# All spreads of logs on GpSimd, the sixth tile turned later, and two tiles of the last stage's weights loaded ahead, in a fused transformer and state-space kernel

### Which function is being tuned?

```python
x = x + attention(layernorm(x))
x = x + ffn(layernorm(x))
x = x + ssm(layernorm(x))
x = x + ffn(layernorm(x))

def ssm(h):                        # 16 heads of 64, 16 states, SiLU after a 4-tap convolution
    gate, xBC, dt = split(h @ W_in)
    x, B, C = split(silu(conv(xBC)))
    dt = softplus(dt + dt_bias); dA = exp(-dt * exp(A_log))
    state = state * dA + (dt * x) outer B      # for each token in turn
    y = state @ C + D_skip * x
    y = y * silu(gate)
    return rmsnorm(y) * norm_w @ W_out

def ffn(h):
    return (silu(h @ gate_w.T * gate_s) * (h @ up_w.T * up_s)) @ down_w.T * down_s
```

### What was edited?

Every high half is spread by GpSimd, just before the low half, and `spread_high` of ScalarE is gone. In a block's first phase ScalarE takes the SiLU of tile 6 before the copy of tile 8, TensorE turns tile 6 behind one more gate projection, and the first segment comes behind another. The weights' buffer `stage` lives through the whole kernel; in the state-space stage it holds `bc`, `c_rows`, `bc_tok`, `cb` and `growing`, and in the last block, once their last readers are done, the first two tiles of the last stage's weights are fetched into it, so that stage starts with `loaded=2`.

```diff
@@ build_ssm, buffers
-        bc = sb("bc", [P, BLOCK])
-        c_rows = sb("c_rows", [P, BLOCK])
+        room = shared[:, :, :].rearrange("p k n -> p (k n)")
+        bc, c_rows = room[:, 0:BLOCK], room[:, BLOCK:2 * BLOCK]
-        bc_tok = sb("bc_tok", [P, J, P])
+        bc_tok = room[:, 2 * BLOCK:3 * BLOCK].rearrange("p (j c) -> p j c", c=P)
-        cb = sb("cb", [P, J, P])
+        cb = room[:, 3 * BLOCK:4 * BLOCK].rearrange("p (j c) -> p j c", c=P)
-        growing = sb("growing", [P, 2, PART * P])
+        growing = room[:, 4 * BLOCK:6 * BLOCK].rearrange("p (k n) -> p k n", k=2)
@@ sync
+                        if c == TILES - 2:
+                            sp.wait_ge(tail_b_made, TILES + PRIME)
+                            sp.wait_ge(grown_c_made, TILES + PRIME)
+                            sp.wait_ge(mix_made, PARTS * TILES + PRIME)
+                            sp.wait_ge(across_done, TILES + PRIME)
+                            sp.wait_ge(state_decayed, TILES + PRIME)
+                            for n in range(2):
+                                sp.dma_start(shared[:, n, :], w_next[n]).then_inc(next_in[n], 16)
                         store(c, k)
@@ gpsimd, spread_la
-                    if q == 0 and p < FIRST_SPREADS:
-                        pool.tensor_tensor(
-                            spread[0][:, :, :], upto[:, :].unsqueeze(1).to_broadcast([P, PART, P]),
-                            la_hi[:, q, p * PART:(p + 1) * PART].bitcast(F32).unsqueeze(2).to_broadcast([P, PART, P]),
-                            ALU.mult).then_inc(first_spread, 1)
+                    pool.tensor_tensor(
+                        spread[0][:, :, :], upto[:, :].unsqueeze(1).to_broadcast([P, PART, P]),
+                        la_hi[:, q, p * PART:(p + 1) * PART].bitcast(F32).unsqueeze(2).to_broadcast([P, PART, P]),
+                        ALU.mult).then_inc(high_spread, 1)
@@ scalar
-                def spread_high(b, q, p):
-                    ...
-                    for k in range(PART):
-                        h = p * PART + k
-                        last = act.activation(spread[0][:, k, :], upto[:, :], ACT.Copy,
-                                              scale=la_hi[:, q, h:h + 1].bitcast(F32))
-                    last.then_inc(high_spread, 1)
-                             (fill, 7), (fill, 8), (silu, 6), (store_tok, 6), (silu, 7), (open_gate, (2, 1)),
-                             (silu, 8), (open_gate, (3, 0)), (store_tok, 7), (open_gate, (3, 1)), (store_tok, 8)]
+                             (fill, 7), (silu, 6), (fill, 8), (open_gate, (2, 1)), (silu, 7), (store_tok, 6),
+                             (open_gate, (3, 0)), (silu, 8), (store_tok, 7), (open_gate, (3, 1)), (store_tok, 8)]
-                    spread_high(b, 0, 3)
                     seg_to_mix(b, 0, 3)
                     for q in range(J - 1):
-                        spread_high(b, q + 1, 0)
-                        if q:
-                            seg_to_mix(b, q + 1, 0)
-                            spread_high(b, q + 1, 1)
-                        else:
-                            spread_high(b, q + 1, 1)
-                            seg_to_mix(b, q + 1, 0)
+                        seg_to_mix(b, q + 1, 0)
                         seg_to_mix(b, q + 1, 1)
-                        spread_high(b, q + 1, 2)
                         square_y(b, q)
                         seg_to_mix(b, q + 1, 2)
-                        spread_high(b, q + 1, 3)
                         high_y(b, q)
@@ tensor
                     convolved(b, 7)
                     convolved(b, 8)
+                    gate_half(b, 2, 1)
                     rows(b, 6)
-                    gate_half(b, 2, 1)
-                    segment(b, 0, 0)
                     decays(b)
                     gate_half(b, 3, 0)
+                    segment(b, 0, 0)
                     rows(b, 7)
@@ build_program
-        build_ssm(nc, new_sem, after[1], after[2], w_ssm, conv, per_head, norm_w, ident, neg_half, x_next)
+        build_ssm(nc, new_sem, after[1], after[2], w_ssm, conv, per_head, norm_w, ident, neg_half, x_next,
+                  w_ffn, stage)
         build_ffn(nc, new_sem, "f2", after[2], out, w_ffn, ffn_scales, down_scale, ident, neg_half,
-                  low_any, stage=None, loaded=0, x_next=x_next, is_last=True)
+                  low_any, stage=stage, loaded=2, x_next=x_next, is_last=True)
```

More of the change, by code:

```diff
@@ L1188, in _, with build_ssm @@
                 either(whole)
-def build_ssm(nc, new_sem, x_in, x_out, w_all, conv, per_head, norm_w, ident, neg_half, x_next):
+def build_ssm(nc, new_sem, x_in, x_out, w_all, conv, per_head, norm_w, ident, neg_half, x_next, w_next, shared):
     T, C = x_in.shape
@@ L1234, in build_ssm @@
     gates = [(0, 0), (1, 0), (0, 1), (1, 1), (2, 0), (2, 1), (3, 0), (3, 1)]
-    FIRST_SPREADS = 3
     order = [("conv", 0), ("conv", 1), ("gate", 0, 0), ("conv", 2), ("gate", 1, 0), ("conv", 3), ("cb", 0),
@@ L1360, in build_ssm @@
         high_spread = sem("high_spread")
-        first_spread = sem("first_spread")
         grow_done = sem("grow_done")
@@ L1391, in build_ssm @@
         y_stored = [sem(f"y_stored{k}") for k in range(2)]
+        next_in = [sem(f"next_in{k}") for k in range(2)]
         def prime(engine, name):
@@ L1470, in _ @@
                 for k in range(2):
+                    sp.wait_ge(next_in[k], 16)
                     sp.wait_ge(y_stored[k], 16 * BLOCKS * J // 2)
@@ L1630, in open_gate @@
                                    proj[at[("gate",) + use] % 2][:, :], ACT.Silu).then_inc(gate_made, 1)
-                def spread_high(b, q, p):
-                    act.wait_ge(la_made, b + 1)
-                    act.wait_ge(seg_done, J * PARTS * b + PARTS * q + p + PRIME)
-                    for k in range(PART):
-                        h = p * PART + k
-                        last = act.activation(spread[0][:, k, :], upto[:, :], ACT.Copy,
-                                              scale=la_hi[:, q, h:h + 1].bitcast(F32))
-                    last.then_inc(high_spread, 1)
                 def seg_to_mix(b, q, p):
@@ L2058, in segment @@
                     pe.wait_ge(spread_made, J * PARTS * b + i + 1)
[L2059 to L2062, removed]
+                    pe.wait_ge(high_spread, J * PARTS * b + i + 1)
                     if i < 2:
@@ L2265, in _ @@
                 dve.memset(neg_half[:, :], -0.5)
+        stage = ctx.enter_context(nc.sbuf_tensor("stage", [P, 2, w_ffn.shape[2]], F32))
         with ExitStack() as passing:
@@ L2273, in own_sem @@
                 return own[-1]
-            stage = passing.enter_context(nc.sbuf_tensor("stage", [P, 2, w_ffn.shape[2]], F32))
             with ExitStack() as attention:
```

### What did one profiled run look like?

One profiled execution on the slowest core, in us unless ns is written; L12 is line 12 of the kernel. 1 busy time (PEld: TensorE's weight loads), 2 busy tenths in 40 slices (PEclk: granted clock), 3 DMA queues, 4 the chain that ended last, 5 costly groups with the idle time before them and its releaser, 6 DMA issues. The chain is left out here.

```text
span 1858.1 us, 26524 instructions
## 1 busy us (share of the span) xinstructions
PE 1716.1 (92%) x9912; PEld 1189.7 (64%) x9912; DVE 1280.1 (69%) x1367; ACT 1039.7 (56%) x1662; POOL 492.1 (26%) x336
## 2 busy tenths in 40 slices
PE   6878899999999998799999689999999999899998
PEld 5753333444444444588887467877878777688886
DVE  5869999999999998443443776677667766243343
ACT  4468998899888875342222545545445554432221
POOL 5653211111001110450110635135034043540110
PEclk9989999999999999899999797999999998899999
DMA  3872231122411300421110500100101100521110
GB/s 109 230 227 64 51 84 46 47 52 76 124 30 35 95 10 29 142 86 68 68 54 15 184 15 7 52 1 24 46 1 35 35 7 30 196 77 46 68 46 23
DMA packets 62218, 122.39 MB, mean 66 GB/s; under 512 B 10896, under 2 KB 11024, under 8 KB 61968
## 3 DMA queue, kind: packets, MB, share of 16 engines
q1 hardware_dynamic: 62096, 120.73, 21.5%
HBM read 93.19 MB, written 27.39 MB: 65 GB/s over the span
## 5 line engine op out<-in xcount | busy, mean ns | idle before, releaser
L691 DVE TENSOR_TENSOR at_sums<-at_sums,at_probs 128x2048 f32<-128x2048 f32 x224 | 541.3, 2416 | 21.2 <-DVE at_sums L691 0.9
L657 ACT ACTIVATE at_probs<-at_lg 128x1024 f32<-128x1024 f32 x431 | 419.5, 1038 | 52.5 <-PE at_lg L773 45.5
L773 PE MATMUL at_lg<-q_stack,k_stack 128*128 128x512 f32 x1024 | 306.6, 419 | 36.6 <-ACT at_probs L657 25.4
L773 PEld LDWEIGHTS at_lg<-q_stack,k_stack 128*128 128x128 f32 x1024 | 175.9, 190 | 211.4 <-ACT at_probs L657 145.6
L1136 PE MATMUL f_gu_ps<-f_u_hi,f_gu_hi 128*128 128x512 f32 x704 | 280.7, 399 | 8.0 <-ACT f_gu_hi L1014 5.2
L1136 PE MATMUL f_gu_ps<-f_u_lo,f_gu_hi 128*128 128x512 f32 x704 | 280.4, 398 | 0.0
L784 PE MATMUL at_pv<-at_probs,v_all 128*32 128x512 f32 x2048 | 246.0, 598 | 0.0
L1075 DVE SCALAR_TENSOR_TENSOR f_h<-f_gu_ps,f_scale,f_act_g 128x512 f32<-128x512 f32 x88 | 66.0, 750 | 206.0 <-ACT f_act_g L1023 205.8
L1023 ACT ACTIVATE f_act_g<-f_gu_ps,f_scale 128x512 f32<-128x512 f32 x88 | 60.5, 688 | 208.4 <-PE f_gu_ps L1136 208.2
L606 POOL TENSOR_TENSOR at_enc<-at_pv_sb,at_inverse 128x512 f32<-128x512 f32 x15 | 41.1, 2741 | 467.1 <-DMA at_inverse<-den_inverse 467.1
L1136 PEld LDWEIGHTS f_gu_ps<-f_u_hi,f_gu_hi 128*128 128x128 f32 x704 | 133.8, 190 | 41.8 <-issue 7.4
(11 more groups left out here) (226 smaller groups left out, 3030.7 us busy)
## 6 DMA issues: line engine op xcount, KB each, us to landing
q_stack<-qk_turned SPq DMA_DIRECT2D x64, 256.0 KB, 5.8
stage<-w_ffn SPq DMA_DIRECT2D x11, 768.0 KB, 7.9
f_stage<-w_ffn SPq DMA_DIRECT2D x11, 512.0 KB, 3.8
qk_turned<-qkv_rot_hi SPq DMA_DIRECT2D x4, 1280.0 KB, 4.9
qk_turned<-qkv_rot_lo SPq DMA_DIRECT2D x4, 1280.0 KB, 8.7
stage<-w_ffn SPq DMA_DIRECT2D x9, 512.0 KB, 3.8
qkv_x<-x SPq DMA_DIRECT2D x16, 256.0 KB, 4.6
k_stack<-qk_turned SPq DMA_DIRECT2D x16, 256.0 KB, 5.5
```

The lines of the kernel that those rows point to most:

```text
L657: act.activation(wide, lg[:, low:high + 1, :].rearrange("p h t -> p (h t)"), ACT.Exp, scale=SCALE).then_inc(exp_done, 1)
L691: dve.tensor_tensor(acc[:, :], first, probs[:, k % RING, :], ALU.add).then_inc(added, 1)
L773: last = pe.matmul(lg[:, bank, :], k_stack[:, u % KV_HEADS, s * P:(s + 1) * P], q_stack[u % 2][:, 2 * half + h, :], start=True, stop=True)
```

### How fast was the old version?

| what | before |
|---|---|
| median of 3 runs | 1859.14 us (1857.06 to 1859.48) |
| time of the profiled execution | 1860.19 us |
| its span | 1858.1 us |
| mean granted TensorE clock | 0.961 |
| TensorE matmul busy | 1716.1 us (92%) |
| VectorE busy | 1280.1 us (69%) |
| ScalarE busy | 1039.7 us (56%) |
| GpSimd busy | 492.1 us (26%) |
| state-space stage in the span | about 1030 to 1587 us |
| last feed-forward stage | from about 1588 us to the end |

### What was predicted before the run?

TensorE was taken to limit the state-space stage; -6 us (later turn), +6.5 us (spreads on GpSimd) and -1 us (early weights) sum to about zero, so 1858 us, no change, range 1850 to 1866 us.

### What happened to the run time?

Slower: a run takes 1.6% more time than it did.

| what | before | after |
|---|---|---|
| median of 3 runs | 1859.14 us | 1890.85 us (1888.38 to 1891.7) |
| ratio after to before | | 1.0159, interval 1.0139 to 1.018 |
| span of the profiled execution | 1858.1 us | 1889.1 us |
| mean granted TensorE clock | 0.961 | 0.948 |
| TensorE matmul busy | 1716.1 us | 1740.8 us |

The account below looks back on a forecast made before the run.

Parts of the forecast that it names:

- the second pass: High spreads on GpSimd, in series behind each segment: 1.6 us a block, +6.5 us over four blocks.
- the clock: TensorE's slow phase in each block's first tile: no loss in the sum, stretched only in the slower case.
- the limit of the stage: State-space stage: TensorE's waits are short and few; changes elsewhere count only where they open or close one.
- its way to a slower time: First-tile waits stretch TensorE's slow phase, GpSimd slows VectorE: 2.5 us more a block, 1868 us; slower by over 0.2%: 0.27.
- The ground given for it: Third block: low spread took 1.49 us, TensorE's segment began 0.13 us after it ended, so GpSimd sets that start.
- The later turn of the sixth tile: Each block's wait for that tile's SiLU goes: 1.3 us four times and 1 us more for the first block, -6 us.
- The weights loaded early: Last stage's start: 0.6 us comes back from loaded weights, with the earlier clock 1 us: -1 us.
- an earlier clock: Last stage's start: raises the 0.6 us from loaded weights to 1 us.
- ScalarE's time set free: ScalarE, no longer making the high spreads: the time set free lies off the path.

### Why was the prediction wrong?

The forecast was no change, 1858 us within 1850 to 1866; measured were 1890.85 us against 1859.14 us, 31.7 us slower. The main cause: moving all high spreads to GpSimd put two passes behind every segment, TensorE's wait for them rose from 4.0 to 18.3 us, and TensorE then ran long stretches at half clock. With the high spreads put back on ScalarE, and the two other parts kept, the kernel took 0.9991 of the time before; with the spreads moved alone it took 1.0178. Of the 30.5 us by which the state-space stage grew, 23.5 us are the same 3752 matmuls taking longer, and the other 7 us are idle time of TensorE (6.7 us if only waits over 0.15 us are counted). The sum of the forecast failed in two terms: the second pass was priced too low (2), and the clock, the larger one, was put at nothing (3).

1. The forecast took TensorE as the limit of the stage, so that a change counts only where it opens or closes one of its waits. Right as a place to look. But it was used as a price, and a wait here costs more than its length.

2. The price of the second pass, the first step that failed: the forecast had 1.4 us at the last part of a block's first tile, kept 0.9 us of it as lost, and took 0.5 us for the next two segments together and 0.1 us for each later tile, 1.6 us a block and 6.5 us in all. The first number was near: in the third block that segment came 1.36 us later behind the products ahead of it, and TensorE waited there 1.18 us in each of the last three blocks. The ground given for it was weaker: before the change the segment began as the eight products ahead of it ended, with no idle time, so GpSimd's pass did not set its start alone; the two only ended together. The later waits were priced far too low, without GpSimd's list being added up. A pass takes 1.04 us alone and 1.48 or 2.02 us beside VectorE, so that a tile's passes with GpSimd's other work fill 13 us without a gap (1406.85 to 1419.84 us), nearly the 15 to 17 us that TensorE took for a tile before the change. Waits of 0.59, 0.60 and 0.88 us follow in the second and third tiles of the third block. In the last three blocks the waits for spreads were 10.8 us where the forecast had 4.8 us.

   The Trainium skill, "SBUF — State Buffer", section "SBUF: two separate sides", says that of a GpSimd instruction and a VectorE one with two inputs in SBUF the one that starts first has their common port for the whole instruction, and the other is blocked. The trace agrees: GpSimd's passes take 1.04 us alone and 1.48 or 2.02 us beside VectorE's instructions such as the weighing of the decays, which itself takes 0.69 us alone and 1.52 us beside them.

3. The clock, left out of the sum, the second step that failed and the larger one. The forecast mentioned it in its way to a slower time, with 2.5 us a block, 10 us in all together with a slower VectorE; that gave 1868 us, 9 of the 31.7 us. It saw the slow phase of a block's first tile stretched, and that happened, from 6.8 to 13.7 us in the third block; it did not see the new slow stretches in the later tiles. By the mean granted clock of the whole program half speed costs up to 25.8 us more than before (1889.1 us x 0.052 against 1858.1 us x 0.039), while all idle time of TensorE in the stage grew by 6.7 us. Behind the third segment of the third block the clock was 0.77, 1.00, 1.00, 0.95 in four stretches of 15 us before and 0.67, 0.84, 0.69, 0.89 after. Three measurements show that the waits bring most of this on. Sixty matmuls that compute nothing, put into the waits of the changed kernel, took it from 1.0159 to 1.0084 of the time before, though they are 14 us of work. A second buffer for the high half, which takes one pass out from behind the segment and leaves GpSimd's work as it is, gave 1.0068; its idle time was that of the kernel before (33.2 against 32.6 us), and the rest was clock, most of it behind a wait of 1.84 us for VectorE in each of three blocks. With the second buffer, and seven such matmuls in each block ahead of those products, the ratio was 1.0005 (0.999 to 1.002): nothing of the loss can be measured any more, with all spreads still on GpSimd. Not every fall comes behind a wait, though: before the change the clock also fell at 1436.5 us, after 38 us in which TensorE had no wait over 0.15 us; in the last 6 us ahead of it the engine did 64 small matmuls (128x64 and 32x64). What brings such a fall stays open. These are the stretches around it, with the granted clock third from the end:

```profile
1433.00:1436.50 3.50, 3.45 (x53) 3.18 (x56) 0.41 (x2) 0.00 (x0) 0.00 (x0) 1.00 0.23 80
1436.50:1440.00 3.50, 3.50 (x45) 3.33 (x40) 3.43 (x5) 1.20 (x2) 0.00 (x0) 0.51 0.27 75
```

   The Trainium skill, "TensorE: Matmul & The Clock Gate", section "HAM oscillation — how this bites in real kernels", describes waits that come back in every round of a loop and let TensorE fall to half clock each time, at a cost of half the time spent there. The waits that the Trainium skill shows there are about 3 to 5 us for a DMA. The trace agrees in kind but with shorter waits, 0.59 to 1.18 us between the matmuls of the third block's tiles, and 51.6 us more at half clock in the whole program (25.8 us x 2).

4. The later turn of the sixth tile, forecast at -6 us: alone it gave 0.9992 (0.9969 to 1.0015), -1.5 us with an interval from -5.8 to +2.8 us. The wait for SiLU fell from 10.0 to 3.7 us as forecast, but the wait for another tile at the same line rose by 1.4 us, the idle time of the stage fell by 3.6 us only, and in the profiled execution its matmuls were busy 2.7 us longer. The sum had set all of a wait's length down as gain.

5. The weights loaded early, forecast at -1 us: from the last stage's first turn to its first weight matmul 5.82 us instead of 6.40 us, 0.6 us won, as the comparison with the first use of loaded weights had said. That is one execution: the five kernels measured with the early load had 5.79 to 6.32 us, the three without it 6.32 to 6.47 us. The 0.4 us more for an earlier clock was not measured by itself.

6. ScalarE's time set free, 61 us of busy time, brought nothing that shows, as forecast: with the spreads moved alone TensorE's wait for ScalarE's SiLU was 10.2 us, as before the change (10.0 us).

### What carries over to other kernels?

Where TensorE is nearly full, do not price a new wait by its length: look at the granted clock around the waits that are there already, and allow for the clock behind it: with the spreads moved alone, 11.2 us more of idle time in the stage came with 24.2 us more of busy time for the same matmuls. Before work is moved to an engine that looks idle (26% here), add up its list over one round of the loop at the durations it has beside the other engines, and see what stands in series behind the instruction that frees its buffer; a second buffer for one operand took away more than half of this loss by the medians.

### What did the runs show of the hardware that was not expected?

- Useless matmuls in idle gaps made a kernel faster: 60 of them, 14 us of work, took 14 us off the time of the changed kernel (1.0159 to 1.0084).
- The fall of the clock moves with small shifts: with a second buffer the first tile of the third block ran at full clock (1.00 against 0.77 before the change) and the second at 0.66 instead of 1.00. One low stretch was exchanged for a longer one. With the later turn alone, three waits of 0.50 and 0.51 us within 6.2 us in the third block were followed by 13.65 us at half clock, while the tiles of the second and the fourth block had no such stretch over 3.5 us.
- Runs of one and the same kernel on one chip spread widely, 1856.14 to 1871.68 us for the kernel before and 1850.49 to 1869.99 us with the later turn alone, and profiles of such kernels put the low stretches in other places; differences under 3 us cannot be told in this kernel with 10 to 19 runs.
